# Top-2 expert layer: sorted blocks served from two tables, nine blocks named by the counts of two token chunks, and the bias of the down matrices after the last block

### Which function is being tuned?

```python
def _L1_xattn_ref(hidden_states, visual_hidden_state):
    fusion_scores = jnp.einsum('bsd,bvd->bsv', hidden_states, visual_hidden_state)
    fusion_probs = jax.nn.softmax(fusion_scores, axis=-1)
    return jnp.einsum('bsv,bvd->bsd', fusion_probs, visual_hidden_state)

def _L1_ffn_ref(x, Wr, br, W1, b1, W2, b2, W3, b3):      # E, D, DFF = 8, 128, 512
    xt = x.reshape(b * s, d)
    logits = xt @ Wr + br
    pr, idx = jax.lax.top_k(logits, 2)
    w = jax.nn.softmax(pr, axis=-1)
    onehot = jax.nn.one_hot(idx, W1.shape[0], dtype=x.dtype)
    cw = jnp.einsum('tk,tke->te', w, onehot)
    y = jnp.zeros_like(xt)
    for e in range(W1.shape[0]):
        h = jax.nn.silu(xt @ W1[e] + b1[e]) * (xt @ W2[e] + b2[e])
        y = y + (h @ W3[e] + b3[e]) * cw[:, e:e + 1]
    return y.reshape(b, s, d)

x = x + jnp.tanh(g_xattn[1]) * _L1_xattn_ref(_layernorm(x), ctx_1024)
x = x + jnp.tanh(g_ffn[1]) * _L1_ffn_ref(_layernorm(x), ...)
```

### What was edited?

- Nine "early" blocks (`EARLY`) are named by the counts of the first two chunks: only blocks that these two chunks fill completely are taken, 9 being the least number that 2048 copies over 8 experts can give. The other 30 (`LATE`) come from a second table made of all counts, without the blocks already taken.
- VectorE makes the early table after routing chunk 2 and ahead of the normalised rows of chunk 3, and the late table where the single table was. The count matmul is part of `route_ranks` of chunks 1 and 3.
- SyncE loads the early blocks once the early table is there and the rows of chunks 0 and 1 have landed. It waits for the late table and the rows of chunks 2 and 3 behind the weights of block 8. Row buffers go from 8 to 12.
- GpSimd makes the scale of chunk 3's normalisation two scatters earlier.
- The bias of the down matrices, with its transposes, copies and additions, is moved behind the last block on TensorE, ScalarE and VectorE.

```diff
--- before.py
+++ after.py
@@ -47,7 +47,10 @@
 ROW = D + 2
 WCOLS = 2 * FF + MT * D + 2 * MT
 B1_AT, B2_AT, W3_AT = 2 * FF, 2 * FF + MT, 2 * FF + 2 * MT
-W_BUFS, X_BUFS = 4, 8
+W_BUFS, X_BUFS = 4, 12
+EARLY_CHUNKS = 2
+EARLY = (2 * EARLY_CHUNKS * CH - E * (P - 1) + P - 1) // P
+LATE = BLOCKS - EARLY
 AHEAD = 3
 L = NC - 1
 GR = 2 * TC
...
@@ -382,6 +391,7 @@
         ROUTE_AT = (5, 7)
         RANK_AT = NT * E
         TOTAL_AT = RANK_AT + NC * GR * E
+        TOTAL_OF = {EARLY_CHUNKS - 1: 0, NC - 1: 1}
         READS = tuple((step, c) for c in range(NC) for step in ("choose", "slots"))
 
         routing = [("logits", 0, 0), ("logits", 2, 0), ("logits", 3, 0)]
@@ -502,9 +512,12 @@
                              (xp[:, :, :, D:D + 1].rearrange("p t k o -> p (t k) o").bitcast(U32), a["home"])):
                 sp.dma_start(dst, src, allow_slow_non_contiguous=True).then_inc(small2_in, 16)
 
-            sp.wait_ge(table_ready, 1)
+            def entry(j, field, most):
+                table, at = (early_table, j) if j < EARLY else (late_table, j - EARLY)
+                return sp.value_load(table[0:1, at, field:field + 1], min_val=0, max_val=most)
+
             def load_weights(j):
-                expert = sp.value_load(table[0:1, j, 0:1], min_val=0, max_val=E - 1)
+                expert = entry(j, 0, E - 1)
                 w = a["wall"][bass.ds(expert, 1)].rearrange("o p n -> (o p) n")
                 if j >= W_BUFS:
                     sp.wait_ge(gated_ready, MT * (j - W_BUFS + 1))
@@ -514,19 +527,31 @@
                 sp.dma_start(wb[:, j % W_BUFS, W3_AT:], w[:, W3_AT:]).then_inc(w3_in[j % W_BUFS], 16)
 
             def load_rows(j):
-                start = sp.value_load(table[0:1, j, 1:2], min_val=0, max_val=SLOTS - P)
+                start = entry(j, 1, SLOTS - P)
                 if j >= X_BUFS:
                     sp.wait_ge(yb_out[j % X_BUFS], 16 * (j // X_BUFS))
                 sp.dma_start(xb[:, j % X_BUFS, :], sorted_x[bass.ds(start, P), :]).then_inc(xb_in[j % X_BUFS], 16)
 
+            sp.wait_ge(early_ready, 1)
             load_weights(0)
-            for c in range(NC):
+            for c in range(EARLY_CHUNKS):
                 sp.wait_ge(rows_out[c], 16 * GR)
             for j in range(W_BUFS + AHEAD):
                 load_rows(j)
                 if 0 < j < W_BUFS:
                     load_weights(j)
-            for j in range(W_BUFS, BLOCKS):
+            for j in range(W_BUFS, EARLY):
+                load_weights(j)
+                if j + AHEAD < EARLY:
+                    load_rows(j + AHEAD)
+
+
+            sp.wait_ge(late_ready, 1)
+            for c in range(EARLY_CHUNKS, NC):
+                sp.wait_ge(rows_out[c], 16 * GR)
+            for j in range(EARLY, EARLY + AHEAD):
+                load_rows(j)
+            for j in range(EARLY, BLOCKS):
                 load_weights(j)
                 if j + AHEAD < BLOCKS:
                     load_rows(j + AHEAD)
@@ -670,10 +695,11 @@
             rstd_of_chunk(3, 0)
             rstd_of_chunk(3, 1)
             for c in range(NC):
-                send_rows(c, range(0, GR // 2))
+                at = (GR // 2, 2)[c] if c + 2 < NC else GR
+                send_rows(c, range(0, at))
                 if c + 2 < NC:
                     rstd_of_chunk(3, c + 2)
-                send_rows(c, range(GR // 2, GR))
+                    send_rows(c, range(at, GR))
 
             for j in range(BLOCKS):
                 pool.wait_ge(yb_ready, j + 1)
@@ -849,10 +875,6 @@
                 copy_xT3(c)
                 second_weights(c)
 
-            for c in range(NC):
-                act.wait_ge(shareT_psum, c + 1)
-                nc.scalar.copy(shareT[:, c, :], bank[4 + c % 2][0:E, :]).then_inc(shareT_ready, 1)
-
             def copy_rowsT(j):
                 act.wait_ge(xbT_psum, j + 1)
                 if j >= 2:
@@ -870,6 +892,10 @@
                                          bias=wb[:, j % W_BUFS, B1_AT + m:B1_AT + m + 1]).then_inc(silu_done, 1)
                 if j + 2 < BLOCKS:
                     copy_rowsT(j + 2)
+
+            for c in range(NC):
+                act.wait_ge(shareT_psum, c + 1)
+                nc.scalar.copy(shareT[:, c, :], bank[6 + c % 2][0:E, :]).then_inc(shareT_ready, 1)
 
         @block.vector
         def _(dve):
@@ -1246,6 +1272,9 @@
             def slots_of(c):
 
                 dve.wait_ge(rank_psum, c + 1)
+                if c in TOTAL_OF:
+                    at = TOTAL_AT + TOTAL_OF[c] * E
+                    nc.vector.tensor_copy(totals[:, TOTAL_OF[c], :], bank[7][:, at:at + E]).then_inc(totals_read, 1)
                 ranks = bank[7][:, RANK_AT + c * GR * E:RANK_AT + (c + 1) * GR * E].rearrange("p (g e) -> p g e", e=E)
                 nc.vector.tensor_tensor(place[:], ranks, is_top[:, c * TC:(c + 1) * TC, :, :].rearrange("p t k e -> p (t k) e"),
                                         ALU.mult).then_inc(counts_read, 1)
@@ -1253,6 +1282,60 @@
                 steps.then(nc.vector.tensor_reduce(slot_f[:, c * GR:(c + 1) * GR], place[:], AX.X, ALU.add))
                 steps.wait()
                 nc.vector.tensor_copy(slot[:, c * GR:(c + 1) * GR], slot_f[:, c * GR:(c + 1) * GR]).then_inc(slots_ready, 1)
+
+            def blocks_of(which):
+
+                dve.wait_ge(totals_read, which + 1)
+                if which == 0:
+                    steps.then(nc.vector.tensor_scalar(totals[:, 0, :], totals[:, 0, :], float(1 - P), None, ALU.add))
+                    steps.wait()
+                steps.then(nc.vector.tensor_tensor(filled[:], totals[:, which, :].rearrange("p (e o) -> p e o", o=1).to_broadcast([P, E, 16]),
+                                                   thr, ALU.is_gt))
+                steps.wait()
+                steps.then(nc.vector.tensor_reduce(nblocks[:], filled[:], AX.X, ALU.add))
+                steps.wait()
+                steps.then(nc.vector.tensor_tensor(upto[:], nblocks[:].rearrange("p (o e) -> p o e", o=1).to_broadcast([P, E, E]), tri8, ALU.mult))
+                steps.wait()
+                steps.then(nc.vector.tensor_reduce(ends[:], upto[:], AX.X, ALU.add))
+                steps.wait()
+
+            def table_of(table, n, ready):
+
+                p, d, e, at = passed[:, 0:n, :], jumped[:, 0:n, :], expert_f[:, 0:n], start_f[:, 0:n]
+                steps.then(nc.vector.tensor_tensor(p, jcol[:, 0:n].rearrange("p (j o) -> p j o", o=1).to_broadcast([P, n, E - 1]),
+                                                   ends[:, 0:E - 1].rearrange("p (o e) -> p o e", o=1).to_broadcast([P, n, E - 1]), ALU.is_ge))
+                steps.wait()
+                steps.then(nc.vector.tensor_tensor(d, p, jump[:, 0:E - 1].rearrange("p (o e) -> p o e", o=1).to_broadcast([P, n, E - 1]), ALU.mult))
+                steps.then(nc.vector.tensor_reduce(e, p, AX.X, ALU.add))
+                steps.wait()
+                steps.then(nc.vector.tensor_reduce(at, d, AX.X, ALU.add))
+                steps.then(nc.vector.tensor_copy(table[:, :, 0], e))
+                steps.wait()
+                nc.vector.scalar_tensor_tensor(table[:, :, 1], at, first_at[:, 0:1], jrow[:, 0:n], ALU.add, ALU.add).then_inc(ready, 1)
+
+            def early_blocks():
+
+                steps.then(nc.vector.memset(taken[:], 0.0))
+                steps.then(nc.vector.memset(first_at[:], 0.0))
+                blocks_of(0)
+                steps.then(nc.vector.tensor_scalar(jump[:], nblocks[:], -float(P), float(REGION), ALU.mult, ALU.add))
+                steps.then(nc.vector.tensor_scalar(taken[:, 1:], ends[:], float(EARLY), None, ALU.min))
+                steps.wait()
+                table_of(early_table, EARLY, early_ready)
+                steps.then(nc.vector.tensor_tensor(used[:], taken[:, 1:], taken[:, 0:E], ALU.subtract))
+                steps.wait()
+
+            def late_blocks():
+
+                dve.wait_ge(early_ready, 1)
+                blocks_of(1)
+                steps.then(nc.vector.tensor_tensor(ends[:], ends[:], taken[:, 1:], ALU.subtract))
+                steps.then(nc.vector.tensor_tensor(jump[:, 0:E - 1], used[:, 1:], nblocks[:, 0:E - 1], ALU.subtract))
+                steps.then(nc.vector.tensor_scalar(first_at[:], used[:, 0:1], float(P), None, ALU.mult))
+                steps.wait()
+                steps.then(nc.vector.tensor_scalar(jump[:], jump[:], float(P), float(REGION), ALU.mult, ALU.add))
+                steps.wait()
+                table_of(late_table, LATE, late_ready)
 
             for b in range(B + 2):
                 if b < B:
@@ -1272,46 +1355,20 @@
                     slots_of((b - 6) // 2)
                     weights_of((b - 6) // 2)
 
+            early_blocks()
             layer_norm_rows(NC - 1)
             slots_of(2)
             weights_of(2)
             choose(3)
             slots_of(3)
             weights_of(3)
-
-            dve.wait_ge(total_psum, 1)
```

(70 more changed lines are left out.)

### Where does the old version spend its time?

One profiled execution on the slowest core, in us unless ns is written; L12 is line 12 of the kernel. 1 busy time (PEld: TensorE's weight loads), 2 busy tenths in 40 slices (PEclk: granted clock), 3 DMA queues, 4 the chain that ended last, 5 costly groups with the idle time before them and its releaser, 6 DMA issues.

```text
span 687.9 us, 9794 instructions
## 1 busy us (share of the span) xinstructions
PE 568.4 (83%) x3277; PEld 338.0 (49%) x3287; DVE 427.8 (62%) x1057; ACT 299.5 (44%) x620; POOL 176.0 (26%) x193
## 2 busy tenths in 40 slices
PE   3628989888998599999999999977653499999980
PEld 2302444444443144444444444456552489999980
DVE  3948688887367977776346667584775134444443
ACT  1602665556668545554353353434321144444430
POOL 2376000010023660005700000020177422333320
PEclk9955799999999799999999999998865599999995
DMA  7598960000059100000000000060012389999956
GB/s 235 167 183 185 186 94 2 2 3 3 1 180 347 58 1 0 1 0 0 1 0 0 1 0 0 0 137 0 1 43 62 111 275 292 317 315 311 324 172 191
DMA packets 53433, 72.32 MB, mean 105 GB/s; under 512 B 11436, under 2 KB 41460, under 8 KB 52964
## 3 DMA queue, kind: packets, MB, share of 16 engines
q1 hardware_dynamic: 50392, 66.75, 34.4%
q0 software_dynamic: 2272, 4.69, 1.9%
q10 hardware_dynamic: 720, 0.27, 0.2%
HBM read 59.53 MB, written 22.08 MB: 119 GB/s over the span
## 4 chain that ended last, share of the span: by engine, by line
PE 39%; DMA 7%; DVE 6%; SPq 6%; issue 3%; POOL 3%; ACT 2%; POOLq 0%; ACTq 0%; DVEq 0%
PE psum L1568 20%; DMA wb<-in_wall_dram 4%; PE psum L1745 3%; PE psum L1565 3%; PE psum L1497 3%; PE psum L1499 2%; DMA sorted_y<-yb,xb 2%; POOL sorted_x L667 2%; DVE hidden L1068 1%; PE psum L1618 1%; SPq L520 1%; SPq L517 1%; SPq L507 1%; PE psum L1675 1%; PE psum L1566 1%
## 5 line engine op out<-in xcount | busy, mean ns | idle before, releaser
L1568 PE MATMUL psum<-hidden,ew 128*128 128x512 f32 x320 | 144.2, 593 | 0.4
L1568 PEld LDWEIGHTS psum<-hidden,ew 128*128 128x128 f32 x320 | 61.0, 191 | 72.5 <-issue 71.4
L716 ACT ACTIVATE probs<-psum 128x512 f32<-128x512 f32 x128 | 72.6, 596 | 51.5 <-PE psum L1393 51.0
L933 DVE TENSOR_REDUCE negmax<-psum 128x4 f32<-128x1024 f32 x64 | 76.3, 1217 | 27.9 <-PE psum L1370 27.6
L1328 DVE SCALAR_TENSOR_TENSOR gated<-psum,wb,silu_g 128x128 f32<-128x128 f32 x156 | 43.9, 345 | 75.9 <-ACT silu_g L869 57.9
L1745 PE MATMUL psum<-xbT,wb 128*128 128x128 f32 x624 | 81.4, 286 | 4.8 <-DMA wb<-in_wall_dram 4.6
L1745 PEld LDWEIGHTS psum<-xbT,wb 128*128 128x128 f32 x624 | 76.8, 201 | 6.8 <-DMA wb<-in_wall_dram 6.7
L869 ACT ACTIVATE silu_g<-psum,wb 128x128 f32<-128x128 f32 x156 | 44.5, 368 | 65.4 <-PE psum L1745 65.2
L681 POOL DMA_INDIRECT sorted_y<-yb,xb x39 | 37.3, 958 | 92.5 <-DVE yb L1320 92.5
L554 POOL TENSOR_SCALAR rstd<-meanvar 128x4 f32<-128x4 f32 x16 | 4.1, 255 | 198.4 <-DVE meanvar L883 198.4
L1393 PE MATMUL psum<-qs,ks 50*128 50x256 bf16 x256 | 47.5, 284 | 7.6 <-ACT probs L716 4.9
(11 more groups left out here) (229 smaller groups left out, 945.4 us busy)
## 6 DMA issues: line engine op xcount, KB each, us to landing
wb<-in_wall_dram SPq DMA_DIRECT2D x39, 516.0 KB, 4.2
wb<-in_wall_dram SPq DMA_DIRECT2D x39, 256.0 KB, 4.5
sorted_x<-in_slots_dram SPq DMA_DIRECT2D x1, 9815.0 KB, 32.6
stacked<-parts SPq DMA_DIRECT2D x8, 384.0 KB, 5.0
qs<-stacked SPq DMA_DIRECT2D x8, 384.0 KB, 7.9
ks<-stacked SPq DMA_DIRECT2D x8, 384.0 KB, 8.7
xb<-sorted_x SPq DMA_DIRECT2D x39, 65.0 KB, 3.3
ctxT<-in_ctxT_dram SPq DMA_DIRECT2D x2, 1024.0 KB, 7.1
```

The lines of the kernel that those rows point to most:

```text
L716: nc.scalar.activation(probs[:, g % 2, h % 4, :, :], s2[n % 2].rearrange("p (k q) -> p k q", k=2), ACT.Exp, scale=float(HD) ** -0.5).then_ ...
L933: nc.vector.tensor_reduce(negmax[:, p].rearrange("p h q -> p (h q)"), psum[:, i:i + 2, :].rearrange("p h (q k) -> p (h q) k", q=2), AX.X, ...
L1568: last = nc.tensor.matmul(dst, ew2[:, j, cols], hidden[:, k - 1, j, c, :], start=False, stop=(j == 3))
```

### How fast was the old version?

| | |
|---|---|
| three timed runs | 3022.49, 700.94 and 690.81 us, median 700.94 |
| profiled execution, its own time | 689.67 us |
| its span in the trace | 687.9 us |
| mean granted TensorE clock | 0.907 |
| PE / DVE / ACT / POOL busy | 83% / 62% / 44% / 26% of the span |
| hardware queue of the weights, rows and stores (q1) | 50392 packets, 66.75 MB, 34.4% of 16 engines' span |
| queue of the indirect transfers (q0) | 2272 packets, 4.69 MB, 1.9% of 16 engines' span, for 32 scatters of rows in and 39 of results |
| weights of a block | 516.0 KB and 256.0 KB, 4.2 and 4.5 us to landing |
| rows of a block | 65.0 KB, 3.3 us to landing |

### Faster or slower?

The kernel now needs 3.1% less time.

| | kernel before | changed kernel |
|---|---|---|
| median of 10 runs | 690.45 us | 669.06 us |
| lowest of them | 685.51 us | 663.35 us |
| ratio, 95% interval | | 0.9694 [0.9655, 0.9733] |
| first profiled execution, its own time | 689.67 us | 681.82 us |
| second profiled execution (experiment below) | | 670.04 us |

The gain is 3.1%, about 21 us. It was forecast as 13 us. The first trace of the changed kernel is 13 us longer than the median of its runs: TensorE's granted clock was 0.84 from 100 to 200 us (1.00 before), in the first attention, where the change does nothing, and the first scatter of rows started at 513.5 instead of 499.1 us.

What follows compares the result with a forecast made beforehand. Waiting for rows bounds the kernel around the change, then weights bound the blocks. The terms -19.3 + 3 + 2 + 1 = -13.3 us, from 690 us, gave 677 us, range 669 to 686.

Steps and rivals of the forecast that it cites:

- The bias of the down matrices: Moved behind the last block: no gain where it stood, in the scatters' shadow, and 0 to 1 us at the end.
- the early start: Block 0 starts once chunk 1's last scatter has landed, at 524.8 instead of 544.1 us: 19.3 us earlier.
- the scatters: In the block stage, 16 scatters now share the transfer engines with weights: a cost of 3 us.
- the seam between the tables: At block 8's weights, late rows have landed or nearly; three row loads ahead of block 9's weights cost about 2 us.
- The blocks are bound by their weights: From the first gated tile on, weight transfers set the blocks' pace, with the transfer engines 0.97 busy in mid-stage.

Runs made afterwards that it cites:

- second profiled execution: The changed kernel measured once more, as it is, with nothing altered: 668.10 us, ratio to the kernel before 0.9686.

### Why was the prediction right in direction, and its sum too small?

The forecast was a gain of 13.3 us, to 677 us with a range of 669 to 686; measured were 669.06 us and a gain of 21 us. That the time lies inside the range, by 0.06 us, is luck: the same kernel measured again took 668.10 us. The main cause of the gain is the early start, which lets SyncE load the rows of the first nine blocks when the scatters of two token chunks have landed and not all four. With all four awaited again and nothing else changed the kernel took 686.55 us, 17.5 us more, of which 15.5 to 16.3 us show in the traces between the first scatter and the end. With 8 row buffers on both sides and the bias at the end, that stretch took 186.0 us without the early start and 171.0 us with it, 15.0 us less. The second cause is the larger set of row buffers, which the forecast never priced.

The forecast added up -19.3 us for the start, +5 us in the block stage (3 for the scatters, 2 for the seam between the tables) and +1 us at the end. In the two traces of the changed kernel the first result came 16.5 and 17.9 us earlier, the block stage, from the first to the 39th result, was 6.4 and 4.7 us shorter, and the end 0.6 and 1.1 us longer. The start was worth a little less than forecast, and the sum was too small because of the block stage.

- **The early start: right.** The forecast said that block 0 waits for 16 scatters instead of 32 and starts 19.3 us earlier. From the first scatter to the first gated tile the kernel before took 52.6 us (499.07 to 551.67) and the changed kernel 33.8 us (500.89 to 534.64): 18.8 us. To the first finished result it was 17.9 us (16.5 us in the other trace), because the last scatter that block 0 needs now lands beside the first weights, in 3.34 and 4.21 us instead of 2.32, and the rows of blocks 2 and 3, which TensorE transposes ahead of the first down matmuls, come late. The second table was ready at 532.9 us in the second trace and held nothing back.

  The landing of that scatter in the chain of waits of the changed kernel, second trace:

```profile
523.30 3.34 DMA sorted_x<-xp,slot
```

  TensorE's weight loads (PEld) wait twice for rows ahead of the first result, here in the timeline of the first trace; in the kernel before these waits were 0.52 and 0.36 us.

```profile
549.44 0.14 PEld L1784 LDWEIGHTS psum<-ident,xb 128*128 128x128 f32 x1 [1.63 <-DMA xb<-sorted_x]
...
552.81 0.14 PEld L1784 LDWEIGHTS psum<-ident,xb 128*128 128x128 f32 x1 [1.44 <-DMA xb<-sorted_x]
```

- **"The blocks are bound by their weights": this step failed.** It was read from a transfer share of 0.97 in mid-stage. From that followed that work added to the transfers costs time: 3 us for 16 scatters. But the rhythm of a block is TensorE's: undisturbed results are 2.79 us apart in both kernels, which is the time of its 16 up matmuls, 8 down matmuls and one transpose. By that rhythm 38 intervals are 36 x 2.79 + 2.68 + 1.36 = 104.5 us, an estimate from the intervals of the traces. The kernel before lost 10.3 us against it, the changed kernel 3.9 and 5.6 us, although it moved the same bytes with 16 scatters in between. When TensorE waits in this stage it is mostly for weights, but its weight loads (PEld) waited for them 6.7 us in all in the kernel before and 3.1 us in the second trace of the changed one. The share says that transfers were in flight, not that they set the pace. The Trainium skill, in Perfetto Trace Analysis, Identifying the Most-Contended Engine, says that the occupancy of the 16 transfer engines misleads, and names the busy share of the weight loads, beside the share of peak arithmetic, as the measure for TensorE. These traces agree: in the 40 us from 600 us on, weight loads were busy for 38.31 us before and for 39.87 and 38.73 us after, at a transfer share of 0.97, 0.98 and 0.96. What the scatters and the seam cost together can be read with 12 row buffers on both sides: without scatters of rows in it the stage took 107.1 to 108.1 us in three traces, with them 108.4 and 110.1 us, so 0.3 to 3.0 us more where the forecast had 5.

- **The row buffers: a term that the sum left out, and its largest miss.** The diff raises them from 8 to 12. With 8, SyncE may load the rows of block j+3 only when the result of block j-5 has landed in `sorted_y`, and the weights of later blocks are issued behind that load. The kernel before waited 7 times for it, 3.7 us in all, and none of the traces with 12 buffers shows such a wait. With 12 buffers alone the kernel before fell from 687.39 to 680.61 us (ratio 0.9883 [0.9778, 0.9987]), its block stage from 114.8 to 107.1 us. The costliest interval stands in the chain of waits of the kernel before:

```profile
643.88 5.20 DMA sorted_y<-yb,xb
...
649.24 0.34 SPq L520
...
650.34 0.34 SPq L511
...
651.97 0.34 SPq L520
...
653.40 5.97 DMA wb<-in_wall_dram
...
659.42 3.66 PE psum L1745 x16
```

  SPq is SyncE's queue, with the row load at L520 and the load of the up matrices at L511. A result takes 5.20 us to land, the row load waits for it, and the weights that TensorE runs dry for are issued behind the next row load, at 653.40 us, take 5.97 us and land at 659.4 us. The wait for the result itself is at most 1.0 us; what makes it count is that SyncE has almost no time to spare. From 649.24 to 651.97 us it waits for nothing, and still needs 2.73 us for one row load and two weight loads; the shortest such turn in the eight traces is 2.71 us, against 2.79 us of a block on TensorE. So SyncE makes up no more than 0.08 us per block (an estimate, the difference of the two), and a late queue stays late. No run changed SyncE's share alone, so this link is read from the traces and not shown by an experiment. The timeline of the same place:

```profile
659.42 3.46 PEld L1745 LDWEIGHTS psum<-xbT,wb 128*128 128x128 f32 x16 [2.38 <-DMA wb<-in_wall_dram]
```

  TensorE's weight loads had stood still for 2.38 us, and then its 16 matmuls took 3.66 us instead of 1.95: that interval between two results is 6.84 us instead of 2.79. In the changed kernel with 8 buffers there are 7 such waits of 8.5 us in all; the longest, 5.0 us, falls where the results queue behind the scatters of chunk 3, and one interval there is 7.30 us. So the 12 buffers are worth 2.4 to 3.4 us in time in the changed kernel (671.46 against 669.06 and 668.10 us, intervals overlapping) and 3.7 to 4.5 us in the traces.

- **The seam between the tables: its wait put too small, its price too high.** Behind the weights of block 8, the last of the first table, SyncE turns to the second table and must have all rows. The forecast had these landed by then or nearly, and put the seam at 2 us. SyncE waited 5.6 and 4.6 us there in the two traces for the rows of chunk 3, but TensorE had loaded blocks to work on, and the intervals around blocks 8 and 9 are 3.51 and 2.79 us (3.66 and 3.01 in the first trace): 0.7 to 1.1 us lost at these two.

- **The bias of the down matrices, moved from ahead of the first block to behind the last: right.** Forecast 0 to 1 us, and no gain where it had stood. Moved alone in the kernel before, it gave a ratio of 1.0015 [0.9973, 1.0058]. In the changed kernel's second trace its fourth addition ends at 658.3 us, and the last chunk of results is added only at 664.1 us, when its reload has landed:

```profile
657.62 0.69 DVE L1395 TENSOR_TENSOR x<-x,psum 128x512 f32<-128x512 f32 x1 [1.02 <-PE psum L1830]
...
664.09 0.69 DVE L1400 TENSOR_TENSOR x<-x,back 128x512 f32<-128x512 f32 x1 [1.10 <-DMA back<-sorted_y]
```

  What the forecast left out is that the early start is only worth its price with the bias moved: put back ahead of block 0, it cost 8.4 to 9.2 us in the traces, and the kernel took 677.55 us.

One thing stays open. The changed kernel with all rows awaited should lie near the kernel before with 12 buffers, and in the traces it does, within 2.2 us (182.8 and 180.6 us from the first scatter to the end). In time they were 686.55 and 680.61 us. The ten runs of the former spread from 681.1 to 690.9 us, with a granted clock of 0.896 to 0.920 over the execution, longer at the lower clock. Its three runs at 0.916 to 0.920 took 681.1 to 683.8 us; the latter has three at 0.915 to 0.923, with 678.3 to 681.2 us, and one at 0.897, with 692.2 us. So at a like clock the two are about 3 us apart (medians of three runs, 683.3 and 680.0 us), and the rest went with the clock of the runs. Whether the changed kernel with all rows awaited draws the lower clock more often, or did so by chance, was not separated. The 17.5 us of the early start carry some of this too. The sizes from the traces do not rest on it: 15 to 16 us for the early start (13 to 14 us if the kernel before with 12 buffers stands for its absence), and 4 to 8 us for the buffers.

### What carries over to other kernels?

A pipeline stage that waits for all of its input can often start on what a part of the input already fixes: here the counts of half the tokens name nine full blocks, and the stage starts 18 us earlier for one small table more. Moving such a start also needs the buffers and the engine order to follow: work that sat in the old gap must leave it, and a buffer whose release runs through a busy queue must be deep enough to outlast that queue. When the binding engine of a stage is to be named, compare its intervals with the shortest ones in the same stage, here 2.79 us; a transfer share near 1 does not name it. And count the time that the issuing queue needs for one turn, here 2.71 us: a queue with so little to spare can hardly make up for a wait.

### What did the runs show of the hardware?

- A short wait of TensorE can cost twice. After 2.38 us without weights the kernel before shows a granted clock of 0.57 from 659 to 663 us, most of it at the lower of the two levels, 1.2 GHz (1.00, the level of 2.4 GHz, on either side), and the 16 matmuls there took 3.66 us instead of 1.95.

```profile
655.00:659.00 4.00, 2.23 (x21) 2.04 (x19) 1.39 (x5) 1.30 (x5) 1.92 (x2) 1.00 0.85 241
659.00:663.00 4.00, 3.58 (x17) 3.58 (x18) 0.00 (x0) 1.14 (x4) 0.00 (x0) 0.57 0.93 367
663.00:667.00 4.00, 4.00 (x38) 4.00 (x37) 2.48 (x10) 1.41 (x5) 0.96 (x1) 1.00 0.08 26
```

  With 8 buffers in the changed kernel the same followed a wait of 2.65 us: 3.37 us for 16 matmuls, clock 0.57.

```profile
552.00:556.00 4.00, 4.00 (x21) 4.00 (x22) 0.65 (x3) 1.40 (x5) 0.00 (x0) 0.57 0.93 308
556.00:560.00 4.00, 3.65 (x33) 3.46 (x32) 1.96 (x7) 1.41 (x5) 0.96 (x1) 1.00 0.99 304
```

  The Trainium skill, in TensorE: Matmul & The Clock Gate, Part 1, says that the throttled state is the default and activity releases it. Both traces agree: the clock fell behind a stretch without weights, and with TensorE at work again it is back at 1.00 in the next row.
- An indirect scatter of 128 rows landed in 2.3 us on quiet transfer engines, in 3.34 and 4.21 us beside the first weights, and the scatters of the results in the loaded stage in 4.2 to 5.1 us at the median. Where GpSimd had scatters of rows to issue back to back it issued one each 1.27 us all the same, with or without that load.
- The stages ahead of the change moved by more than many changes do: the first scatter started between 495.9 and 513.5 us in eight traces, the latest one in the trace with the clock at 0.84 in the first attention.
